# Values' copies of the right half split between ScalarE and VectorE, another choice of PSUM banks for the projection, and new orders of the queues in the second layer

### What is the reference?

```python
v = x @ Wv
vp = jnp.pad(v, ((0, 0), (PAD, PAD), (PAD, PAD), (0, 0)))
patches = jnp.stack([vp[:, i:i + STRIDE * h:STRIDE, j:j + STRIDE * w:STRIDE, :]
                     for i in range(K) for j in range(K)], axis=3)      # K = 3
patches = patches.reshape(Bn, h * w, KK, HEADS, HEAD_DIM)
pooled = x.reshape(Bn, h, STRIDE, w, STRIDE, C).mean(axis=(2, 4))
a = pooled.reshape(Bn, h * w, C) @ Wa + ba
a = softmax(a.reshape(Bn, h * w, HEADS, KK, KK) * SCALE, axis=-1)
out = jnp.einsum('bnhpq,bnqhd->bnphd', a, patches)
...   # acc: the 9 results of each position are added into the positions that they stand for
return acc[:, PAD:PAD + Hn, PAD:PAD + Wn, :].reshape(...) @ Wp + bp
```

### What does the change do?

Right values are copied by two engines: ScalarE the even heads, VectorE the odd heads (`dve_values`); left values stay with ScalarE. On ScalarE the spreads are cut into passes, so that one pass stands between two copies of values, and the first weights of the next image are spread between the copies of units 4 and 5. On VectorE all transposes of a turn come before the centrings, and residuals are placed between single transposes. The projection uses `OB[0:6]`, `OB[2]`, the two `VB`, `OB[3:6]` in place of `OB` twice, so the next image's units wait for other residual groups. GpSimd scales earlier, SyncE's store of part 1 moves ahead of a load, and two transfers of 64 partitions become one of 128.

```diff
@@ -712,6 +712,10 @@
         SAVED = [0, 0, 0, 1, 3, 4]
         WRAPS = 3
         PROJ = 12
+        PB = OB[0:6] + [OB[2]] + VB + OB[3:6]
+        AFTER = [None] * 6 + [2, None, None, 3, 4, 5]
+        BANK_OF = [0, 1, 6, 9, 10, 11]
+        VB_USES = [7, 8]
         NORMS = 8
 
...
@@ -956,8 +960,10 @@
             for kb in range(V_BANKS):
                 if kb >= 2:
                     pe.wait_ge(v_ready, V_BANKS * (2 * i + g) + kb - 1)
+                    if g == 1:
+                        pe.wait_ge(v_odd, V_BANKS * i + kb - 1)
                 elif g == 0:
-                    at(pe, v_ready, V_BANKS * 2 * i - 1 + kb)
+                    at(pe, res_done, LEAD + PROJ * (i - 2) + VB_USES[kb] + 1)
                 else:
                     pe.wait_ge(a_centred, JP * (i + 1) - kb)
                 for n in range(VB_TILES * kb, min(VB_TILES * (kb + 1), V_TILES)):
@@ -970,29 +976,43 @@
                                            start=(kc == 0), stop=(kc == NC - 1))
                 mm.then_inc(v_raw, 1)
 
+        def values_of(g, kb, par):
+
+            n0 = V_TILES * g + VB_TILES * kb
+            n1 = min(n0 + VB_TILES, V_TILES * (g + 1))
+            rows64 = slice(64 * par, 64 * par + 64)
+            return (vbd[rows64, n0:n1, :, HD * par:HD * (par + 1)],
+                    VB[kb % 2][rows64, 0:(n1 - n0) * CH].rearrange("p (n h d) -> p n h d", h=NHP, d=HD))
+
         def act_values(act, i, g, kb):
             act.wait_ge(v_raw, V_BANKS * (2 * i + g) + kb + 1)
             if kb == 0:
                 at(act, o_raw, NU * UB * (i - 1) + NU // 2 * UB * (g + 1))
-            n0 = V_TILES * g + VB_TILES * kb
-            n1 = min(n0 + VB_TILES, V_TILES * (g + 1))
-            for par in range(2):
-                rows64 = slice(64 * par, 64 * par + 64)
-                copy = act.activation(vbd[rows64, n0:n1, :, HD * par:HD * (par + 1)],
-                                      VB[kb % 2][rows64, 0:(n1 - n0) * CH]
-                                      .rearrange("p (n h d) -> p n h d", h=NHP, d=HD), ACT.Copy)
+            for par in range(2 - g):
+                dst, src = values_of(g, kb, par)
+                copy = act.activation(dst, src, ACT.Copy)
             copy.then_inc(v_ready, 1)
+
+        def dve_values(dve, i, kb):
+
+            dve.wait_ge(v_raw, V_BANKS * (2 * i + 1) + kb + 1)
+            if kb == 0:
+                at(dve, o_raw, NU * UB * i)
+            dst, src = values_of(1, kb, 1)
+            dve.tensor_copy(dst, src).then_inc(v_odd, 1)
 
 
 
         def pe_unit(pe, i, u):
             g = u // 3
-            pe.wait_ge(v_ready, V_BANKS * (2 * i + g) + (3 if u % 3 == 0 else V_BANKS))
+            pe.wait_ge(v_ready, V_BANKS * (2 * i + g + 1))
+            if g == 1:
+                pe.wait_ge(v_odd, V_BANKS * (i + 1))
             pe.wait_ge(t_ready, KINDS * NHP * (2 * i + g) + (KINDS if u % 3 == 0 else KINDS * NHP))
             for b in range(UB):
                 k = UB * u + b
                 if k < 6:
-                    pe.wait_ge(res_done, LEAD + PROJ * i - 5 + k)
+                    pe.wait_ge(res_done, LEAD + PROJ * (i - 1) + BANK_OF[k] + 1)
                 else:
                     pe.wait_ge(folded, ADDS * (NU * i + u - 2) + b + 1)
                     pe.wait_ge(copied, COPIES * (NU * i + u - 2) + (b + 1 if b < 2 else COPIES))
@@ -1072,30 +1092,35 @@
 
 
 
-        def pe_proj(pe, i):
+        def pe_proj(pe, i, front):
             pe.wait_ge(y_ready, WRAPS * (i + 1))
             for j in range(PROJ):
                 r0 = 2 * (j // 3)
                 tiles = ([(r0, 0), (r0, 1)], [(r0, 2), (r0 + 1, 2)], [(r0 + 1, 0), (r0 + 1, 1)])[j % 3]
-                if j >= 6:
-                    pe.wait_ge(res_done, LEAD + PROJ * i + j - 5)
+                if AFTER[j] is not None:
+                    pe.wait_ge(res_done, LEAD + PROJ * i + AFTER[j] + 1)
+                if PB[j] in VB:
+                    kb = V_BANKS - 2 + VB.index(PB[j])
+                    last = i + 1 if front else i
+                    pe.wait_ge(v_ready, V_BANKS * (2 * last + 1) + kb + 1)
+                    pe.wait_ge(v_odd, V_BANKS * last + kb + 1)
                 for kc in range(3):
                     for half, (row, part64) in enumerate(tiles):
                         first = WIN * row + SHIFT + 1
                         tokens = (slice(0, ROW), slice(0, ROW // 2), slice(ROW // 2, ROW))[kc]
                         moving = y[min(kc, 1)][:, first:first + WIN, SHIFT + 1:]
-                        mm = pe.matmul(OB[j % 6][64 * half:64 * half + 64, tokens],
+                        mm = pe.matmul(PB[j][64 * half:64 * half + 64, tokens],
                                        wp_sb[:, kc, 64 * part64:64 * part64 + 64],
                                        moving.rearrange("p r (w n) -> p w r n", n=WIN),
                                        start=(kc == 0), stop=(kc > 0), skip_group_check=True)
                 mm.then_inc(proj_raw, 1)
 
         def dve_residual(dve, i, pr):
-            dve.wait_ge(res_loaded[pr % 2], 48 * (2 * i + pr // 2 + 1))
+            dve.wait_ge(res_loaded[pr % 2], 32 * (2 * i + pr // 2 + 1))
             for j in range(3 * pr, 3 * pr + 3):
                 past(dve, proj_raw, PROJ * i + j + 1)
                 r = rb[:, pr % 2, j % 3, :]
-                dve.scalar_tensor_tensor(out=r, in0=OB[j % 6][:, 0:ROW], scalar=bp[:, j % 3 % 2:j % 3 % 2 + 1], in1=r,
+                dve.scalar_tensor_tensor(out=r, in0=PB[j][:, 0:ROW], scalar=bp[:, j % 3 % 2:j % 3 % 2 + 1], in1=r,
                                          op0=ALU.add, op1=ALU.add).then_inc(res_done, 1)
 
         block = ctx.enter_context(nc.Block())
@@ -1135,13 +1160,12 @@
                 if front:
                     sp.wait_ge(pooled_ready, 2 * NC * (i + 2))
                     sp.sem_inc(passed, 1)
-                past(sp, out_stored[pr % 2], 64 * (2 * i + pr // 2))
+                past(sp, out_stored[pr % 2], 48 * (2 * i + pr // 2))
                 sp.sem_inc(passed, 1)
                 s = pr % 2
                 two = x1[bass.ds(i, 1), :, 2 * pr * ROW:2 * (pr + 1) * ROW].rearrange("a p (k n) -> (a p) k n", k=2)
                 for chip, dram in ((rb[:, s, 0:3:2, :], two[0:128, :, :]),
-                                   (rb[0:64, s, 1, :], two[128:C, 0, :]),
-                                   (rb[64:128, s, 1, :], two[128:C, 1, :])):
+                                   (rb[:, s, 1, :], two[128:C, :, :].rearrange("p k n -> k p n"))):
                     sp.dma_start(chip, dram).then_inc(res_loaded[pr % 2], 16)
 
             def store(i, pr):
...
@@ -1169,13 +1192,12 @@
                 if norms:
                     load_for_norm(i + 2, 4)
                 load_for_residual(i, 2)
+                store(i, 1)
                 if norms:
                     load_for_norm(i + 2, 5)
-                store(i, 1)
+                load_for_residual(i, 3)
                 if norms:
                     load_for_norm(i + 2, 6)
-                load_for_residual(i, 3)
-                if norms:
                     load_for_norm(i + 2, 7)
                 store(i, 2)
                 store(i, 3)
...
@@ -1229,6 +1251,8 @@
                 pool_wait_unit(pool, i, 2)
                 pool_save(pool, 0, 2 * NM, 1)
                 pool_save(pool, 0, 3 * NM, 2)
+                if front:
+                    pool_scale(pool, i + 1, 2)
                 pool_wait_unit(pool, i, 3)
                 pool_add(pool, i, 1, NM, 3)
                 pool.wait_ge(yfix, YFIX * i + 5)
@@ -1240,12 +1264,11 @@
                 pool_add(pool, i, 0, NM, 0)
                 pool_add(pool, i, 0, 2 * NM, 1)
                 if front:
-                    pool_scale(pool, i + 1, 2)
+                    pool_scale(pool, i + 1, 0)
                 pool_wait_unit(pool, i, 5)
                 pool_add(pool, i, 0, 3 * NM, 2)
                 pool_wrap_y(pool, i)
                 if front:
-                    pool_scale(pool, i + 1, 0)
                     pool_scale(pool, i + 1, 1)
                 if norms:
                     for n in range(NORMS):
...
@@ -1289,30 +1314,38 @@
                 add(i, 1)
                 add(i, 2)
                 turn(i, 1, 0)
+                turn(i, 1, 1)
                 if front:
-                    for jp in range(2):
+                    for jp in range(JP):
                         dve_centre(dve, i + 1, jp)
-                for n, k in enumerate(ORDER):
-                    dve_turn(dve, i, 1, 1, k)
-                    if front:
-                        dve_centre(dve, i + 1, 2 + n)
-                if front:
-                    for jp in range(5, JP):
-                        dve_centre(dve, i + 1, jp)
-                    dve_total(dve, i + 1, 0)
+                        if jp == 5:
+                            dve_total(dve, i + 1, 0)
+                    dve_reciprocal(dve, i + 1, 0)
+                    dve_total(dve, i + 1, 1)
```

(81 more changed lines are left out.)

### What does the profiler show before the change?

One profiled execution on the slowest core, in us unless ns is written; L12 is line 12 of the kernel. 1 busy time (PEld: TensorE's weight loads), 2 busy tenths in 40 slices (PEclk: granted clock), 3 DMA queues, 4 the chain that ended last, 5 costly groups with the idle time before them and its releaser, 6 DMA issues. The chain is left out here.

```text
span 7323.4 us, 187238 instructions
## 1 busy us (share of the span) xinstructions
PE 6566.9 (90%) x67716; PEld 5018.4 (69%) x67716; DVE 5147.1 (70%) x7926; ACT 4245.3 (58%) x11171; POOL 1929.6 (26%) x2511
## 2 busy tenths in 40 slices
PE   7999999999999999999999668888888888888887
PEld 5777777777777777777677457666666766666666
DVE  6787878888787888878787546556655565656555
ACT  4555555555555555555555356666666666666665
POOL 1111111111111111111111244444444444444442
PEclk9999999999999999999999888999989999899999
DMA  1212111121211112121111123233333333333233
GB/s 33 53 26 53 26 39 39 26 53 26 53 26 42 37 26 53 26 53 26 46 33 26 44 48 73 70 77 81 81 71 81 81 81 81 81 72 73 71 78 84
DMA packets 569765, 393.12 MB, mean 54 GB/s; under 512 B 417747, under 2 KB 566132, under 8 KB 566325
## 3 DMA queue, kind: packets, MB, share of 16 engines
q1 hardware_dynamic: 569396, 387.26, 21.6%
HBM read 233.02 MB, written 154.14 MB: 53 GB/s over the span
## 5 line engine op out<-in xcount | busy, mean ns | idle before, releaser
L358 POOL TENSOR_TENSOR prob<-prob,rtotal 128x1176 f32<-128x1176 f32 x256 | 559.1, 2184 | 3570.8 <-DVE rtotal L353 3570.8
L927 ACT ACTIVATE z<-a 32x126 f32<-32x126 f32 (+1 forms) x4608 | 1218.2, 296 | 273.8 <-DVE t L948 173.4
L948 DVE STREAM_TRANSPOSE t<-z 128x1536 f32<-128x1536 f32 x576 | 1010.7, 1782 | 405.0 <-ACT z L927 403.9
L240 PE MATMUL l_bank<-xn,wqkv 96*128 96x392 f32 (+1 forms) x3072 | 1080.0, 498 | 45.5 <-ACT q L251 41.9
L967 PE MATMUL l_bank<-wv,xn 96*64 96x96 f32 x14336 | 765.7, 277 | 272.7 <-ACT vbd L981 245.1
L1004 PE MATMUL l_bank<-t,vbd 128*64 128x144 f32 (+2 forms) x12288 | 840.3, 300 | 184.9 <-DVE rb L1098 109.9
L1004 PEld LDWEIGHTS l_bank<-t,vbd 128*64 128x64 f32 x12288 | 783.9, 143 | 250.4 <-DVE rb L1098 119.2
L967 PEld LDWEIGHTS l_bank<-wv,xn 96*64 96x64 f32 x14336 | 738.2, 160 | 295.4 <-ACT vbd L981 266.6
L240 PEld LDWEIGHTS l_bank<-xn,wqkv 96*128 96x128 f32 (+1 forms) x3072 | 569.7, 189 | 533.1 <-ACT q L251 62.0
L274 PE MATMUL l_bank<-wqkv,xn 96*128 96x192 f32 (+1 forms) x4096 | 782.3, 332 | 0.0
L392 ACT ACTIVATE pt<-l_bank 128x384 f32<-128x384 f32 x1024 | 474.7, 489 | 526.5 <-PE l_bank L367 526.2
(11 more groups left out here) (104 smaller groups left out, 9633.2 us busy)
## 6 DMA issues: line engine op xcount, KB each, us to landing
x<-in_x SPq DMA_DIRECT2D x32, 2352.0 KB, 13.0
x_scratch<-x SPq DMA_DIRECT2D x32, 2352.0 KB, 11.8
pooled<-x_scratch SPq DMA_DIRECT2D x512, 147.0 KB, 3.0
rb<-x_scratch SPq DMA_DIRECT2D x128, 392.0 KB, 3.5
out<-rb SPq DMA_DIRECT2D x128, 294.0 KB, 3.0
out<-rb SPq DMA_DIRECT2D x384, 98.0 KB, 2.7
rb<-x_scratch SPq DMA_DIRECT2D x256, 98.0 KB, 3.5
wqkv<-in_w_qkv SPq DMA_DIRECT2D x1, 436.5 KB
```

The source lines that it names most:

```text
L240: mm = pe.matmul(QK[n % 2][:, 0:ROW], wqkv[0:rows, kc, n * 128:(n + 1) * 128], xn[0:rows, s, kc, :, 0:NTOK], start=(kc == 0), stop=(kc == ...
L358: pool.tensor_tensor(pr, pr, rtotal[:, :].unsqueeze(2).broadcast_to([128, PAIRS * HEADS, NTOK]), ALU.mult).then_inc(prob_ready, 1)
L927: act.activation(diagonal, src[:, qy, p0:p1, :, :], ACT.Copy).then_inc(signal, 1)
L948: dve.transpose(t[:, hp, REGION[k]:REGION[k] + NCOL * 32].rearrange("p (y x l b) -> p x y b l", y=K, l=32, b=2), z[:, k, :].rearrange("p ( ...
```

### How long did it take before?

| | before |
|---|---|
| median of 3 runs | 7319.52 us |
| profiled execution, its own time | 7325.19 us |
| span of its trace | 7323.4 us |
| mean granted TensorE clock | 0.956 |
| TensorE matmul busy | 6566.9 us (90%) |
| VectorE busy | 5147.1 us (70%) |
| ScalarE busy | 4245.3 us (58%) |
| GpSimd busy | 1929.6 us (26%) |

### What happened to the run time?

Slower: a run takes 6.2% more time than it did.

The kernel got slower: 7775.99 us against 7321.42 us, ratio 1.062 (95% interval 1.0601 to 1.0638). TensorE's busy time rose by 60 us (6566.9 to 6627.2), so most of the 455 us are waits.

The account below looks back on a forecast made before the run. TensorE was taken as busiest, about 95 us per image, with 15.1 us idle to win. Left half about 3 us, right half 0 or 0.5 lost, tail 1.5 to 2: about 4.3, times 31, so 7185 us; slower case 7400 us.

Parts of the forecast that it names:

- the sum: Whole kernel: about 4.3 us won per image, times 31, so 130 us, giving 7185 us.
- the next image's units wait 1.5 to 2 us less: Tail, from one image to the next: the next image's third bank waits about 1.5 to 2 us less.
- the chain loses a transfer each way: Tail, store of part 1 to load of part 3: one transfer fewer each way, within the 1.5 to 2 us.
- two groups would start without residuals: Tail, next image's units: new banks let two unit groups start without residuals, within the 1.5 to 2 us.
- The smaller step: Tail: the residual of part 1 moves up by about 2 us.
- Left half: Left values and logits: copies ahead of half spreads remove most of two waits; net gain about 3 us per image.
- The wait of the logits' third group for the last transpose: Left half, logits: about 4 us in one piece, roughly what the logits lose today.
- Right half: Right values: the copy is halved but ScalarE arrives later; 0, or 0.5 us lost.
- ScalarE's late arrival: Right half: next image's first spreads, waiting for GpSimd's scaling, stand among unit copies; counted within 0 or 0.5 us lost.
- The forecast of a slower case: Early spreads hold ScalarE, VectorE's transposes hold the bank: 3 us more there, no left-half gain, 7400 us.

### Why was the prediction wrong?

**Main cause.** The kernel is slower because the residual's middle third, 128 rows of 1,568 bytes, goes in one transfer whose DRAM side has an outermost dimension of 2, in its loads and in its stores, and here such a transfer is slow. On the path that decides when the next image's units may start (stores of parts 0 and 1, then load and residual of part 3) the stores went from 2.40 and 4.21 us to 7.25 and 10.85 and the load from 4.10 to 7.53, and the stage of units 0 to 2 from 14.6 to 29.3 us per image. With those transfers alone put back as two of 64 partitions, the changed kernel took 7410.8 us instead of 7776.0, so they are 365 of the 455 us; put alone into the kernel before, they made it 7706.6 us. With two transfers of 64 partitions whose DRAM side got an outermost dimension of 2 as well, it was 7793.9 us again, so the shape costs and not the size or the number.

How the DMA engines were used shows in two windows, the first over most of a store of 2.40 us in the kernel before, the second over the last 4 us of a store of 10.87 us in the kernel after (start:end, us, busy of each engine, TensorE clock, busy share of the 16 DMA engines, GB/s):

```profile
5047.60:5049.70 2.10, 2.10 (x22) 1.23 (x20) 2.10 (x2) 1.97 (x7) 1.77 (x5) 1.00 0.81 216
```

```profile
5518.00:5522.00 4.00, 4.00 (x88) 4.00 (x86) 0.90 (x4) 3.79 (x15) 0.00 (x0) 1.00 0.14 47
```

A share of 0.14 of 16 is 2.2 engines, moving 47 GB/s where 216 were moved before. The packets of the traces say the same: rows of 1,568 bytes in flight at a time were 14 on average in the kernel before (5047.6 to 5048.6 us) and 2.1 in the kernel after (5515.5 to 5521.2 us), and the median row took 66 ns in both, so a row is not slower, fewer are moved at once. With the two split transfers of the same shape it was 2.1 as well. The Trainium skill, "DMA: Bandwidth & Descriptors", section "Rules for kernel authors", says that an outermost dimension of fewer than 16 confines a whole transfer to at most that many DMA engines; the 2.2 engines of this trace agree with its 2. The same section advises one transfer of 128 partitions rather than two to disjoint halves; in this shape the runs say the opposite, 7776.0 us with one and 7410.8 with two.

**Where the sum failed.** The prediction let the next image's units wait 1.5 to 2 us less: the residual of part 1 would move up by about 2 us, "the chain loses a transfer each way", and two groups would start without residuals. The step that failed is the lost transfer. It counted a joined transfer as a gain, no longer than the ones it replaced, and did not price its access pattern, although the rearrangement stood in the diff. What was put at 1.5 to 2 us won per image was 14.7 us lost in the units, 1.0 us of it given back in the projection. The smaller step failed too: counted from the start of the projection, the residual of part 1 ends after 12.3 us where it was 13.0, so it moved up by 0.7 us. Even with the transfers split, projection and units 0 to 2 together took 35.3 us against 35.1 before, so the earlier residual and the new banks won nothing there.

**Left half: right in direction, too large.** About 3 us per image were forecast, from copies that no longer stand behind a whole spread. With the transfers split, the left values fell by 4.0 us (17.8 to 13.8), but the logits rose by 2.1 (16.4 to 18.5): net 1.9. The wait of the logits' third group for the last transpose had been foreseen at about 4 us; with the transfers split it is 0.9 to 3.7 us, by image. What was missed was the clock. In the kernel before the logits start at a granted clock of 1.00; with the transfers split their first 32 matmuls run at 0.50, and take 6.75 us with gaps left out (1.00 is the upper of the clock's two levels, 2.4 GHz, and 0.50 the lower, 1.2 GHz). The first row is of the kernel before, the second of the changed kernel with its transfers split (start:end, us, TensorE busy, clock, DMA share, GB/s):

```profile
5093.00:5097.00 4.00, 4.00 (x40) 1.00 0.00 0
```

```profile
5116.80:5124.40 7.60, 6.75 (x32) 0.50 0.00 0
```

Putting the centrings back among the transposes took the kernel with split transfers from 7410.8 to only 7387.6 us, with left values and logits together at 32.4 us, as without it: moving the wait did not remove it.

**Right half: the price of the early spreads was mis-sized.** It was put at 0 to 0.5 us lost; 4.2 us were lost (13.9 to 18.1 us per image), also with the transfers split (18.0). The mechanism was named in the prediction, as what could make the kernel slower: the first spreads of the next image wait for GpSimd's scaling (3.68 us), the unit copies and the copies of values stand behind them in ScalarE's queue, and TensorE waits 4.29 us for the first bank. The sum put ScalarE's late arrival at next to nothing; its first copy came 7.07 us after the first matmul. Only about half of the loss is waiting. The rest is again the clock: the 40 matmuls right behind that wait took 3.47 us, as long as the 80 ahead of it. One image's right values show it as a whole, the first row of the kernel before, the second of the changed kernel with its transfers split: TensorE is busy for 13.33 instead of 11.18 us with the same matmuls, at a mean granted clock of 0.71 instead of 0.88.

```profile
5025.60:5039.30 13.70, 11.18 (x230) 10.99 (x228) 4.16 (x5) 10.83 (x32) 7.79 (x13) 0.88 0.01 1
```

```profile
5049.90:5067.70 17.80, 13.33 (x229) 12.86 (x224) 8.38 (x14) 14.51 (x50) 7.77 (x13) 0.71 0.00 1
```

With the spreads moved behind those copies and the residuals in the old order, on top of split transfers, right values took 11.7 us and the kernel 7200.0 us, 1.6% less than before. So the change gains once the joined transfers, the early spreads and the new places of the residuals are taken out. That its gain of 4.2 us per image is near the 4.3 of the forecast is chance: 2.2 come from the right values, forecast at nothing, 1.7 from the left half and 0.4 from projection and units 0 to 2. How much of the 2.2 us is the split by head parity, and how much the new order around it, was not separated.

**The forecast of a slower case** stood at 7400 us and priced only the early spreads, at 3 us in the right half, with no gain in the left. The changed kernel without its joined transfers came to 7410.8 us, but this is luck: the right half lost 4.2 us, the left half gained 1.9, and the expected gain of the next image's units was missing. The joined transfers, the larger part, were in no rival.

### What carries over to other kernels?

Read the access pattern of every transfer that a diff touches, on both sides: here one larger transfer in place of two was a loss, because its outermost dimension was 2, and a rearrangement that puts a 2 in front is easy to overlook. Price a transfer that stands between a store and a reload of the same buffer as part of the critical path, not as background traffic. In queues that run in order, an instruction that waits for another engine is paid by all behind it, so work that is done early should stand behind the copies that TensorE waits for (here 211 us in all, with the orders moved along with it).

### What was unexpected of the hardware?

Transfers on few DMA engines go along with delays of others. GpSimd waits for loads of its own input, whose shape did not change; between 4700 and 6700 us it waited 247.7 us for them in the kernel before (first line), 475.3 us in the changed kernel (second) and 289.4 us with the transfers split (third). The columns are us in total, times, longest us:

```profile
POOL xn L827 <- DMA pooled<-x_scratch: 247.7, 111, 4.9
```

```profile
POOL xn L831 <- DMA pooled<-x_scratch: 475.3, 74, 11.8
```

```profile
POOL xn L831 <- DMA pooled<-x_scratch: 289.4, 87, 8.3
```

The loads themselves take longer: from issue to landing 3.6 us in the median and 9.1 at most in the changed kernel, against 3.0 and 5.9 before and 3.0 and 5.7 with the transfers split. Another part of GpSimd's wait may be that loads are issued later, since SyncE issues them in order with its waits for the stores (174.5 us of waiting in this stretch, 32.1 before); the two were not separated.

And where waits in one stage became shorter, TensorE's lower clock showed in the next stage instead: the left values ran at 0.75 and 0.61 in the kernel before (5077.0 to 5093.0 us) and at 1.00 with split transfers (5103.0 to 5116.8 us), whose logits then started at 0.50, after 1.42 us of waiting for ScalarE. That the one brought about the other was not tested.
